# Expert results written to token order by indirect stores, and loaded back with 8 plain transfers per combination

### What is the reference?

```python
def _L1_ffn_ref(x, Wr, W1, b1, W2, b2):          # 16 experts, 2 per token
    probs = jax.nn.softmax(jnp.einsum('bld,ed->ble', x, Wr), axis=-1)
    top_p, top_idx = jax.lax.top_k(probs, TOP_K)
    gating = jnp.sum(jax.nn.one_hot(top_idx, N_EXPERTS, dtype=probs.dtype) * top_p[..., None], axis=-2)
    ...
    def step(y, params):
        W1e, b1e, W2e, b2e, ge = params
        h = jax.nn.gelu(jnp.einsum('bld,df->blf', x, W1e) + b1e, approximate=False)
        out = jnp.einsum('blf,fd->bld', h, W2e) + b2e
        return (y + ge[..., None] * out, None)
    ...
    return x + y
```

### What does the change do?

In routing, products on TensorE turn the slots round: for each slot tile they give, per partition, the row in token order that this slot's result belongs to (`row_of`). A slot that no pair has taken gets a row of its own in the first 512 rows of `rows_y`. In the loop VectorE copies the tile's column of `row_of` to `y_at`, and GpSimd's store of `y` becomes an indirect transfer to `rows_y`. Each token has 4 rows there in the first mixture and 2 in the others, so the combination loads each token tile with one plain transfer, issued by SyncE; GpSimd keeps only the norm's part.

```diff
--- before.py
+++ after.py
@@ -34,7 +34,10 @@
 C_IOTA = C_LT + P
 C_K1 = C_IOTA + P
 C_K2 = C_K1 + 2
-C_N = C_K2 + 4
+C_ROW3 = C_K2 + 4
+C_ROW2 = C_ROW3 + 3 * NT
+C_OWN = C_ROW2 + 2 * NT
+C_N = C_OWN + 48
 
 
 class Chain:
@@ -297,9 +300,9 @@
         with nc.Block() as block:
             @block.sync
             def _(sp):
-                for slots in (T.slots_x, T.slots_y):
-                    sp.dma_start(slots.rearrange("(n p) d -> p n d", p=P),
-                                 T.zeros[:, :].unsqueeze(1).to_broadcast([P, slots.shape[0] // P, D])
+                for rows in (T.slots_x, T.rows_y):
+                    sp.dma_start(rows.rearrange("(n p) d -> p n d", p=P),
+                                 T.zeros[:, :].unsqueeze(1).to_broadcast([P, rows.shape[0] // P, D])
                                  ).then_inc(T.s_cleared, 16)
 
             @block.tensor
@@ -839,6 +842,8 @@
         self.name, self.E, self.K, self.shared, self.renormalise = name, experts, picks, shared, renormalise
         self.biased = biased
         self.C = picks
+        self.stride = 4 if picks == 3 else 2
+        self.col = C_ROW3 if picks == 3 else C_ROW2
 
         most = (N_TOK * self.C + experts * (P - 1)) // P
         self.tiles = -(-most // 4) * 4
@@ -876,6 +881,13 @@
         for u in range(U):
             for n in range(len(self.arrays)):
                 self.load(sp, n, slice(u, u + 1), u)
+
+
+def whole_part(chain, dve, out, numbers, unit):
+
+    chain(dve.tensor_scalar(out, numbers, 1.0 / unit, 0.5 / unit - 0.5, ALU.mult, ALU.add))
+    chain(dve.tensor_scalar(out, out, ROUND, None, ALU.add))
+    chain(dve.tensor_scalar(out, out, ROUND, None, ALU.subtract))
 
 
 def route_stage(nc, T, m, weights, meanwhile=None):
@@ -906,12 +918,18 @@
         start = sb("start", [P, E])
         slot = sb("slot", [P, NT, E])
         slot_of = sb("slot_of", [P, C, NT, E])
-        slot_f = sb("slot_f", [P, C, NT])
+        slot_f = sb("slot_f", [P, C * NT])
+        within = sb("within", [P, C * NT])
+        tile_at = sb("tile_at", [P, C * NT])
+        is_within = sb("is_within", [P, C * NT, P])
+        row_in_tile = sb("row_in_tile", [P, C * NT, m.tiles])
+        row_f = sb("row_f", [P, m.tiles])
         past = sb("past", [1, m.tiles, E])
         map_f = sb("map_f", [1, m.tiles + 1])
         round_used = sb("round_used", [1, m.tiles // U])
-        s_c, s_sh, s_e, s_tk, s_rk, s_sl, s_map = sems(
-            nc, ctx, f"{name}r", "chain", "shifted", "exps", "taken", "ranks", "slots", "experts")
+        s_c, s_sh, s_e, s_tk, s_rk, s_sl, s_rt, s_wi, s_row, s_rowf, s_map = sems(
+            nc, ctx, f"{name}r", "chain", "shifted", "exps", "taken", "ranks", "slots", "row_in_tile", "within", "rows",
+            "rows_read", "experts")
         iota = T.consts[:, C_IOTA:C_IOTA + E]
         over_tiles = lambda x: x.unsqueeze(1).to_broadcast([P, NT, E])
         over_experts = lambda x: x.unsqueeze(2).to_broadcast([P, NT, E])
@@ -927,6 +945,13 @@
                           start=True, stop=True).then_inc(s_rk, 1)
                 if meanwhile:
                     meanwhile["pe"](pe)
+                pe.wait_ge(s_rt, 1)
+                for n in range(C * NT):
+                    if n % NT == 0:
+                        pe.wait_ge(s_wi, n // NT + 1)
+                    mm = pe.matmul(T.ps[:, 3, 0:m.tiles], is_within[:, n, :], row_in_tile[:, n, :],
+                                   start=(n == 0), stop=(n == C * NT - 1))
+                mm.then_inc(s_row, 1)
 
             @block.scalar
             def _(act):
@@ -999,9 +1024,9 @@
                                         pick[:, :, :, :].rearrange("p c t e -> p c (t e)"),
                                         slot[:, :, :].rearrange("p t e -> p (t e)").unsqueeze(1)
                                         .to_broadcast([P, C, NT * E]), ALU.mult))
-                chain(dve.tensor_reduce(slot_f[:, :, :].rearrange("p c t -> p (c t)"),
-                                        slot_of[:, :, :, :].rearrange("p c t e -> p (c t) e"), AX_X, ALU.add))
-                dve.tensor_copy(m.slots[:, :, :], slot_f[:, :, :]).then_inc(s_sl, 1)
+                chain(dve.tensor_reduce(slot_f[:, :], slot_of[:, :, :, :].rearrange("p c t e -> p (c t) e"),
+                                        AX_X, ALU.add))
+                dve.tensor_copy(m.slots[:, :, :].rearrange("p c t -> p (c t)"), slot_f[:, :]).then_inc(s_sl, 1)
 
                 chain(dve.tensor_tensor(past[:, :, :],
                                         T.consts[0:1, C_IOTA:C_IOTA + m.tiles].unsqueeze(2)
@@ -1031,8 +1056,30 @@
                             chain(dve.tensor_tensor(m.gates[:, :, :], m.gates[:, :, :], weighted, ALU.add))
                     if m.shared:
                         chain(dve.tensor_scalar(m.gates[:, :, 0:1], m.gates[:, :, 0:1], 1.0, None, ALU.add))
+                whole_part(chain, dve, tile_at[:, :], slot_f[:, :], P)
+                chain(dve.scalar_tensor_tensor(within[:, :], tile_at[:, :], -float(P), slot_f[:, :],
+                                               ALU.mult, ALU.add))
+                in_tiles = [P, C * NT, m.tiles]
+                chain(dve.tensor_tensor(
+                    row_in_tile[:, :, :], T.consts[:, C_IOTA:C_IOTA + m.tiles].unsqueeze(1).to_broadcast(in_tiles),
+                    tile_at[:, :].unsqueeze(2).to_broadcast(in_tiles), ALU.is_equal))
+                dve.tensor_tensor(row_in_tile[:, :, :], row_in_tile[:, :, :],
+                                  T.consts[:, m.col:m.col + C * NT].unsqueeze(2).to_broadcast(in_tiles),
+                                  ALU.mult).then_inc(s_rt, 1)
+                for k in range(C):
+                    part = slice(k * NT, (k + 1) * NT)
+                    dve.tensor_tensor(is_within[:, part, :],
+                                      T.consts[:, C_IOTA:C_IOTA + P].unsqueeze(1).to_broadcast([P, NT, P]),
+                                      within[:, part].unsqueeze(2).to_broadcast([P, NT, P]),
+                                      ALU.is_equal).then_inc(s_wi, 1)
                 if meanwhile:
                     meanwhile["dve"](dve)
+                dve.wait_ge(s_row, 1)
+                chain = Chain(dve, s_rowf)
+                chain(dve.scalar_tensor_tensor(row_f[:, :], T.ps[:, 3, 0:m.tiles], 0.0,
+                                               T.consts[:, C_OWN:C_OWN + m.tiles], ALU.is_equal, ALU.mult))
+                chain(dve.tensor_tensor(row_f[:, :], row_f[:, :], T.ps[:, 3, 0:m.tiles], ALU.add))
+                dve.tensor_copy(m.row_of[:, :], row_f[:, :])
 
             @block.gpsimd
             def _(pool):
@@ -1058,11 +1105,13 @@
             gatesT = ctx.enter_context(nc.sbuf_tensor(f"{m.name}c_gatesT", [E, N_TOK], F32))
             s_b, s_tp, s_gT, s_bm = sems(nc, ctx, f"{m.name}b", "bias", "transposed", "gatesT", "bias_products")
         with nc.Block() as block:
-            if bias is not None:
-
-                @block.sync
-                def _(sp):
-                    sp.dma_start(b[:, :], bias).then_inc(s_b, 16)
+            @block.sync
+            def _(sp):
+                rows = T.rows_y[U * P:U * P + m.stride * N_TOK, :].rearrange("(t p k) d -> p t k d", p=P, k=m.stride)
+                for t in range(NT):
+                    sp.dma_start(y[:, t, :, :], rows[:, t, 0:m.C, :]).then_inc(m.s_gathered[t], 16)
+                    if t == 0 and bias is not None:
+                        sp.dma_start(b[:, :], bias).then_inc(s_b, 16)
 
             @block.tensor
             def _(pe):
@@ -1093,10 +1142,6 @@
             @block.gpsimd
             def _(pool):
                 for t in range(NT):
-                    for k in range(m.C):
-                        pool.indirect_dma_start(
-                            y[:, t, k, :], None, T.slots_y,
-                            bass.IndirectOffsetOnAxis(m.slots[:, k, t:t + 1], 0)).then_inc(m.s_gathered[t], 16)
                     if t >= 3:
                         norm.pool(pool, t - 3)
                     if t >= 6:
@@ -1120,7 +1165,7 @@
                                           ALU.add).then_inc(s_h, 1)
                     dve.wait_ge(s_h, NT)
                 for t in range(NT):
-                    dve.wait_ge(m.s_gathered[t], 16 * m.C)
+                    dve.wait_ge(m.s_gathered[t], 16)
                     for k in range(m.C):
                         chain(dve.scalar_tensor_tensor(T.h[:, t, :], y[:, t, k, :], m.gate[:, k, t:t + 1],
                                                        T.h[:, t, :], ALU.mult, ALU.add))
@@ -1186,10 +1231,11 @@
         x = sb("x", [P, U, D])
         xsT = sb("xsT", [P if halves else DC + 1, U, 2, P])
         y = sb("y", [P, U, D])
+        y_at = sb("y_at", [P, U], U32)
         s_x = sems(nc, ctx, f"{name}e", *[f"x{u}" for u in range(U)])
         s_out = m.s_stored
-        s_tp, s_xs, s_1, s_ymm, s_y, s_one = sems(
```

(17 more changed lines are left out.)

### What did one profiled run look like?

How to read it: one execution, slowest core, us unless ns; L and a number is a source line. 1 busy time by engine, 2 the same in 40 slices (tenths; PEclk the granted TensorE clock), 3 DMA queues, 4 the chain that set the end, 5 groups by cost and what they waited for, 6 DMA issues and landing times. The chain is left out here.

```text
span 1532.7 us, 22989 instructions
## 1 busy us (share of the span) xinstructions
PE 1215.7 (79%) x7352; PEld 940.2 (61%) x7352; DVE 653.2 (43%) x1682; ACT 447.2 (29%) x1059; POOL 276.0 (18%) x363
## 2 busy tenths in 40 slices
PE   6856996396299858807899999097688899999998
PEld 5634664175199726707899898034466344479998
DVE  3452553555011145431111111459243734669990
ACT  1323442042033214202223332033232423245430
POOL 1133333522311142240000000531211000000000
PEclk8866997587599957658999999588589899999999
DMA  7632883100579520044767774103100222212121
GB/s 244 217 112 86 252 252 94 47 2 4 178 247 301 180 72 1 1 172 156 262 236 250 260 268 160 46 13 52 21 1 3 112 78 83 75 62 83 62 83 42
DMA packets 86458, 186.65 MB, mean 122 GB/s; under 512 B 17895, under 2 KB 50251, under 8 KB 80110
## 3 DMA queue, kind: packets, MB, share of 16 engines
q1 hardware_dynamic: 76158, 164.04, 33.8%
q0 software_dynamic: 9792, 20.07, 4.0%
q10 hardware_dynamic: 432, 1.57, 0.3%
HBM read 159.25 MB, written 26.39 MB: 121 GB/s over the span
## 5 line engine op out<-in xcount | busy, mean ns | idle before, releaser
L2252 PE MATMUL ps<-kan_basis,kan_w 128*128 128x512 f32 x384 | 166.9, 598 | 8.9 <-DVE kan_basis L2232 8.9
L2260 PEld LDWEIGHTS ps<-kan_w,kan_basis 128*128 128x128 f32 x1024 | 166.4, 190 | 1.0 <-issue 1.0
L2260 PE MATMUL ps<-kan_w,kan_basis 128*128 128x192 f32 x1024 | 166.8, 326 | 0.3 <-PE ps L2260 0.3
L1382 PE MATMUL ps<-m_h,m2e_w 128*128 128x128 f32 x1152 | 134.1, 278 | 8.3 <-issue 7.6
L2232 DVE SCALAR_TENSOR_TENSOR kan_basis<-kan_knot,kan_spline 128x1024 f32<-128x1024 f32 (+1 forms) x112 | 107.0, 993 | 76.2 <-PE ps L2252 72.0
L1382 PEld LDWEIGHTS ps<-m_h,m2e_w 128*128 128x128 f32 x1152 | 132.2, 194 | 10.6 <-issue 9.6
L2252 PEld LDWEIGHTS ps<-kan_basis,kan_w 128*128 128x128 f32 x384 | 73.7, 192 | 101.7 <-issue 101.7
L1223 DVE COPY m2e_xsT<-ps 128x128 f32<-128x128 f32 x36 | 10.2, 283 | 180.9 <-PE ps L1212 180.9
L1412 ACT ACTIVATE m_h<-ps,m2e_w 128x128 f32<-128x128 f32 x144 | 41.1, 368 | 140.8 <-PE ps L1382 140.8
L236 PE MATMUL ps<-consts,xn 128*96 128x128 f32 x96 | 27.9, 397 | 59.3 <-DVE xn L200 59.3
L1043 POOL DMA_INDIRECT slots_x_out<-xn,m_slots x56 | 56.4, 1006 | 79.5 <-DVE m_slots L1004 63.3
(11 more groups left out here) (462 smaller groups left out, 2303.4 us busy)
## 6 DMA issues: line engine op xcount, KB each, us to landing
m2e_w<-in_e_w SPq DMA_DIRECT2D x36, 1154.0 KB, 7.7
m1e_w<-in_e_w SPq DMA_DIRECT2D x24, 576.0 KB, 5.5
kan_w<-in_kan_w SPq DMA_DIRECT2D x12, 1024.0 KB, 4.8
kan_w<-in_kan_w SPq DMA_DIRECT2D x16, 768.0 KB, 4.1
m0e_w<-in_e_w SPq DMA_DIRECT2D x32, 336.0 KB, 3.8
m0e_w<-in_e_w SPq DMA_DIRECT2D x32, 291.0 KB, 3.5
m1e_w<-in_e_w SPq DMA_DIRECT2D x24, 387.0 KB, 5.0
m2e_w<-in_e_w SPq DMA_DIRECT2D x36, 258.0 KB, 2.8
```

The costliest lines, as they stand in the source:

```text
L1382: mm = pe.matmul(out, w23[:, u, k * F + j * P:k * F + (j + 1) * P], h1[:, u, k * P:(k + 1) * P], start=(k == 0), stop=(k == FC - 1))
L2252: mm = pe.matmul(T.ps[:, 4 * half + j, :], w[:, i % WRING, k * HID + j * P:k * HID + (j + 1) * P], basis[:, b % RING, 0:HALF], start=start ...
L2260: mm = pe.matmul(T.ps[:, 4 * half + t, 0:D], basis[:, b % RING, c * HALF + t * P:c * HALF + (t + 1) * P], w[:, i % WRING, (2 * k + c) * D: ...
```

### How long did it take before?

| | us |
|---|---|
| median of 3 runs | 1534.06 (1533.27 to 1535.3) |
| the profiled execution, its own time | 1534.45 |
| its span in the profile | 1532.7 |
| TensorE busy | 1215.7 (79%) |
| VectorE busy | 653.2 (43%) |
| ScalarE busy | 447.2 (29%) |
| GpSimd busy | 276.0 (18%) |

### What was expected?

The prediction took GpSimd's serial gather issues to bound the three combinations. A gain of 27 us less 12.5 us of routing and loop costs left 14.5, giving 1519.5 us, with a range of 1508 to 1529.

### Faster or slower?

Run time went down by 1.7%.

The change made the kernel faster: 1507.06 us (1502.71 to 1507.55, 4 runs) against 1533.66 us (1531.02 to 1535.3, 4 runs). The ratio is 0.9826, with a 95% interval of 0.9804 to 0.9847; of 1533.66 us that is 26.7 us (23.5 to 30.1). The profiled execution took 1507.55 us and its span is 1505.6 us, 27.1 less than the span before.

A forecast was written before the change was run, and what follows sets the result against it.

The forecast's parts named there:

- The way the gain comes: Combinations: GpSimd issues 24, 16 and 16 gathers one behind another, 972 ns each; VectorE's 41.4 us of waits lie on the path.
- The size of the gain: Three combinations: taking the gathers away removes most of VectorE's 41.4 us of waits and gains about 27 us.
- The wait for the third mixture's first load: Third combination: of this 15.7 us wait, spanning the stage change and a first landing, 11 us stay.
- waits on the norm or the first loads: Combinations: 3 us of the remaining gather waits come back in this form.
- The price of the routing: First routing: about 6 us of VectorE comparisons and 24 small products, mostly hidden; about 3 us show.
- The two later routings: Second and third mixtures: the same added routing work is done under their scatters.
- The price in the loops: Expert loops: later landing of the last stores and copies of the table's column, 9.5 us together.
- The last stores of each loop: Ends of the three loops: with indirect issue they land later, 1.5 us three times.
- The copies of the table's column: Loops: 92 copies ahead of VectorE's copy of the result may show as 5 us, mostly in the first loop.
- every tile delayed by the dearer store: Loops: 92 times 0.41 us is 38 us against 27 gained, about 1545 us; slower by over 0.2% had chance 0.06.

### Why was the prediction right about the way and wrong about the size?

**The main cause, stated outright.** The kernel became faster because the combination's loads stopped being indirect. GpSimd issued a gather every 1.26 us (0.96 and a gap of 0.30). In the first mixture, with three gathers per token tile, VectorE therefore began a new tile every 3.8 us, and every 4.3 us on average once GpSimd's part of the norm stood between the gathers; after the change the step is 1.6 to 2.2 us, which is VectorE's own work. With the gathers put back into the changed kernel it took 1540.2 us; with the same number of transfers, of the same size and still from GpSimd, but plain, 1508.6 us. Moving them to SyncE (1508.9 us) and merging them into 8 (1507.1 us) added nothing that the times can tell. What moving them did do is small: in the third mixture the first load starts 8.0 us after the start of the last store and not 11.1. The Trainium skill, in "Perfetto Trace Analysis", section "DMA Instruction — SWDGE (GPSIMD)", says that the profiler ends such an instruction when its descriptors are written, and not when the data have moved. The traces agree: the gathers' records are 0.96 us long, and they land 2.6 us after issue at the median.

**The way the gain comes: right.** The prediction named GpSimd's issues one behind another, and that VectorE's waits for them lie on the path.

**The size of the gain: too small.** It was put at 27 us; the three combinations went from 131.1 to 100.7 us, 30.4 us. The wait for the third mixture's first load was put at 11 us and 12.0 stayed. The step that failed is that 3 us more were to come back as waits on the norm or the first loads. The waits for loads fell by 29.1 us, and about 3 us did come back, but from the bias: the multiply-adds of the first and second combination start later, counted from the last store, by 1.9 and 1.1 us. The bias is now issued behind the first large load, and in the first mixture TensorE's bias products start 3.5 us after the issue of the bias in place of 2.1. With plain transfers from GpSimd, where the bias goes first, the first combination took 35.6 us and not 37.3. The norm went the other way. GpSimd, free of the gathers, did its part of the norm in time, and the 1.6 us that VectorE had waited for it in the third mixture are gone too; VectorE's own busy time in the three combinations is 2.1 us less.

**The price of the routing: a little too small.** "About 3 us show" was the forecast; the first routing is 4.2 us longer. The step that was short is what hides there: 7 us of new VectorE work stand ahead of the shared expert, whose last add starts at 131.68 us in place of 124.83 (which the forecast took for its end), and 5.5 us of products behind it, where the scatters, the last of which ends at 131.65 us, cover nothing any more. The two later routings were to hide their work under their scatters. The second did; the third is 1.0 us longer, and there two scatters that ran beside VectorE's new comparisons took 1.64 and 1.97 us in place of 0.96. With the routing's additions alone the kernel took 1535.3 us, 2.9 above the kernel before with an interval from 0 to 5.5.

**The price in the loops: mis-sized, and the main error.** Two terms were forecast, 9.5 us together, and no measured number was given for either size. The last stores of each loop were to land 1.5 us later, three times. From the start of the last store to SyncE's first issue in the combination it is 6.6 us before and 7.0 after in the first mixture, 5.9 and 6.4 in the second, so 0.4 to 0.5 each, no more than the longer issue. The copies of the table's column were to show as 5 us, mostly in the first loop; they take 0.15 us each, and that loop is 115.6 us long in both traces. Over the three loops the whole change came to 0.2 us less, 497.0 us before and 496.8 after.

A part of that is luck. With the routing alone, and so with plain stores, the loops are already 3.8 us shorter, 493.2 us. This goes with two waits of TensorE for which the profile shows no releaser. The kernel before has one of 4.6 us in the third loop; in the kernel after, and in four kernels that lie between the two (the routing alone, the gathers put back, and plain loads per pick from GpSimd or from SyncE), the longest of that kind is 0.9 us, and this loop is 4.9 to 6.1 us shorter. All five have a wait of 3.6 to 4.3 us about 50 us into the second loop instead, which is 2.8 to 6.4 us longer. So neither shift needs the indirect stores; why the waits moved stays open. What the stores cost is best read against the routing alone: the four traces with indirect stores have 496.8 to 498.1 us in the loops, 3.6 to 4.9 more than its 493.2, most of it in the second loop. The times agree: with the gathers back, 1540.2 us is 4.9 above the 1535.3 of the routing alone (means 1540.1 and 1534.9, standard errors 1.5 and 0.8). About half of the 9.5 us is thus what the stores can have cost. Whether the stores themselves do it is not shown: the mean granted TensorE clock of the second loop is 0.92 of full speed in these four traces, and 0.95 in the kernel before and with the routing alone.

**The sum.** Forecast: 27 less 12.5, a gain of 14.5 us. In the traces: 30.4 for the combinations, less 4.2 for the first routing, and 0.9 from everything else, 27.1 in all. Of the 12.6 us between the two, 9.7 are the loops, 3.4 the combinations and 0.7 the rest of the program, less 1.2 for the routing. The measured 1507.06 us lies 0.9 us below the range's end of 1508. The way in which the time was to end on the other side, every tile delayed by the dearer store, did not come about: an indirect store was 0.42 to 0.43 us dearer, about as said, and GpSimd still sat idle in the loops (30.1 us before the 32 stores of the first, 232.6 us before the 36 of the third).

### What carries over to other kernels?

When transfers are issued one behind another by one engine, compare the step of their issues, gap included, with what the consumer needs per tile; where it is the longer one, as here with 3.8 to 4.3 us against 1.6 to 2.2, it sets the stage. Move the indirection to where its engine has idle time: the same rows cost about 30 us when they were gathered in a stage that had nothing else to do, and at most about 5 us, with 4 us more for the routing that says where they go, when they were scattered in loops in which GpSimd had time to spare. Before putting a price on a dearer instruction, look at the idle time of its engine in that loop. And where a sum of stages comes out near nothing, look at the stages one by one: here a loop that lost a wait hid one that gained a wait.

### What did the runs show of the hardware that was not expected?

A GpSimd scatter of the first routing took 0.96 us as a rule, but twice as long at two places where VectorE now runs its new comparisons on operands in SBUF (the kernel after; timeline of GpSimd):

```profile
103.08 0.96 POOL L1090 DMA_INDIRECT slots_x_out<-xn,m_slots  x1 [0.30 <-issue]
104.34 1.92 POOL L1090 DMA_INDIRECT slots_x_out<-xn,m_slots  x1 [0.30 <-issue]
106.56 0.96 POOL L1090 DMA_INDIRECT slots_x_out<-xn,m_slots  x1 [0.30 <-issue]
107.83 1.96 POOL L1090 DMA_INDIRECT slots_x_out<-xn,m_slots  x1 [0.31 <-issue]
110.09 0.96 POOL L1090 DMA_INDIRECT slots_x_out<-xn,m_slots  x1 [0.30 <-issue]
```

```profile
104.27 1.16 DVE L1063 TENSOR_TENSOR m0r_row_in_tile<-consts,m0r_tile_at 128x960 f32<-128x960 f32 x1
105.46 1.16 DVE L1066 TENSOR_TENSOR m0r_row_in_tile<-m0r_row_in_tile,consts 128x960 f32<-128x960 f32 x1
106.53 3.56 DVE L1071 TENSOR_TENSOR m0r_is_within<-consts,m0r_within 128x1024 f32<-128x1024 f32 x3
```

The second fence is VectorE in the same stretch. The routing alone shows the same two scatters (1.92 and 1.96 us), and the kernel with one plain transfer per pick from SyncE a third long one (2.02 us). The Trainium skill, in "SBUF — State Buffer", section "SBUF: two separate sides", says that the two engines share a pair of ports as an exclusive lock, which VectorE takes in its two-port modes, and with two inputs in SBUF only against a GpSimd instruction that reads SBUF. It adds that descriptors made on GpSimd wait while a VectorE instruction in a two-port mode runs. The comparisons here have two inputs in SBUF; whether a scatter counts as reading SBUF no run shows. The long issues would fit the lock, but the scatter at 106.56 lay under a comparison too and took 0.96 us, so the trace agrees in part only. In the first routing this cost nothing: the stage ended with the table, not with the scatters. The third routing ends with its scatters, of which two took 1.64 and 1.97 us beside the comparisons; it is 1.0 us longer in the kernel after, and 0.7 to 1.7 us in the four kernels that lie between the two.
